# Graph network on one core: edge flags made by GpSimd during the second convolution, denominators summed from bf16 parts

## The edit

Three parts. The flags of all chunks are worked out by GpSimd while the second convolution runs: it loads a chunk's destinations and base, makes the destinations less the base as pairs (`TO`), the run flags (`PEN`, `FRP`, `LASTF`) and the carry flags (`CARRY`), 344 floats per partition, and stores them to HBM (`flags_d`). The attention loads this record in place of the destinations; VectorE makes no flags any more. The denominators are summed with the bf16 one-hots `hotb` instead of the f32 ones, and the weights `ex` are split into three bf16 parts (`exb`): ScalarE makes the first and the second, VectorE the two remainders, and `read_den` adds up three sums. ScalarE makes its second copy between the first and the second of its copies of the turned one-hots.

```diff
+FW = 18 * TILES + TILES + 2
+PEN, FRP, LASTF, CARRY, TO = (slice(i, i + n) for i, n in (
+    (0, 16 * TILES), (16 * TILES, TILES), (17 * TILES, TILES), (18 * TILES, 2), (18 * TILES + 2, TILES)))
...
+            def flag_window(pool, k, u):
+
+                base = pool.value_load(plan_i[0:1, bass.ds(k, 1), 0], min_val=0, max_val=E)
+                pool.dma_start(win_f[:, u], bass.AP(dst_lin.tensor, base, [[TILES, P], [1, TILES + 2]])
+                               ).then_inc(s_wf[u], 16)
+                pool.dma_start(base_f[:, u], bass.AP(plan_d.tensor, k * 2, [[0, P], [1, 2]])).then_inc(s_wf[u], 16)
+
+            def flag_chunk(pool, it, u, first=False):
+
+                k = it * UNROLL + u
+                pool.wait_ge(s_wf[u], (it + 1) * 32)
+                pool.sem_inc(s_gate, 1)
+                if not first:
+                    pool.wait_ge(s_fst[u], it * 16)
+                    pool.sem_inc(s_gate, 1)
+                ch = Chain(pool, s_fp, k * 9 + 2, s_gate)
+                rec, own = flags[:, u], base_f[:, u, 1:2]
+                pool.tensor_scalar(rec[:, TO].bitcast(BF16).rearrange("p (j t) -> p j t", t=2),
+                                   win_f[:, u, 1:TILES + 1].unsqueeze(2).to_broadcast([P, TILES, 2]),
+                                   own, None, ALU.subtract)
+                ch.step(pool.tensor_scalar(dwa[:], win_f[:, u], own, None, ALU.subtract))
+                ch.step(pool.tensor_tensor(same[:], dwa[:, 0:TILES + 1], dwa[:, 1:TILES + 2], ALU.subtract))
+                ch.step(pool.tensor_scalar(same[:], same[:], 0.0, None, ALU.is_equal))
+                ch.step(pool.tensor_scalar(fr[:], dwa[:, 1:TILES + 1], dwa[:, 1:2], None, ALU.is_equal))
+                ch.step(pool.tensor_tensor(cc[:, 1:2], same[:, 0:1], notp0[:], ALU.mult))
+                ch.step(pool.tensor_tensor(cc[:, 0:1], cc[:, 1:2], fr[:, TILES - 1:TILES], ALU.mult))
+                pool.tensor_scalar(rec[:, CARRY], cc[:], -1.0, BIG, ALU.add, ALU.mult)
+                pen = rec[:, PEN].rearrange("p (h j) -> p h j", j=TILES)
+                pool.tensor_scalar(pen[:, :, 1:TILES],
+                                   same[:, 1:TILES].unsqueeze(1).to_broadcast([P, HEADS, TILES - 1]), -1.0, BIG,
+                                   ALU.add, ALU.mult)
+                pool.tensor_scalar(rec[:, FRP], fr[:], -1.0, BIG, ALU.add, ALU.mult)
+                ch.step(pool.tensor_tensor(rec[:, LASTF], same[:, 1:TILES + 1], inner[:], ALU.mult))
+                ch.step(pool.tensor_scalar(rec[:, LASTF], rec[:, LASTF], -1.0, 1.0, ALU.mult, ALU.add))
+                ch.step(pool.memset(pen[:, :, 0:1], -BIG))
+                pool.dma_start(flags_d[bass.ds(k, 1)].rearrange("o p n -> (o p) n"), rec).then_inc(s_fst[u], 16)
+
             LINKS2 = 17
...
+                @block.gpsimd
+                def _(pool):
+                    for k in range(AHEAD):
+                        flag_window(pool, k, k)
+                    pool.memset(inner[:], 1.0)
+                    pool.memset(notp0[:], 1.0).then_inc(s_fp, 1)
+                    pool.wait_ge(s_fp, 1)
+                    pool.affine_select(inner[:], inner[:], pattern=[[1, TILES]], compare_op=ALU.not_equal,
+                                       fill=0.0, base=1 - CAP, channel_multiplier=TILES)
+                    pool.affine_select(notp0[:], notp0[:], pattern=[[0, 1]], compare_op=ALU.not_equal,
+                                       fill=0.0, base=0, channel_multiplier=1).then_inc(s_fp, 1)
+                    pool.wait_ge(s_fp, 2)
+                    n = pool.value_load(niter_i[0:1, 0:1], min_val=UNROLL, max_val=MAXCH // UNROLL)
+                    for u in range(UNROLL):
+                        flag_window(pool, u + AHEAD, (u + AHEAD) % UNROLL)
+                        flag_chunk(pool, 0, u, True)
+                    with pool.Fori(1, n) as it:
+                        for u in range(UNROLL):
+                            flag_window(pool, it * UNROLL + (u + AHEAD), (u + AHEAD) % UNROLL)
+                            flag_chunk(pool, it, u)
+                    for u in range(AHEAD):
+                        flag_chunk(pool, n, u)
+                    for u in range(UNROLL):
+                        pool.wait_ge(s_fst[u], n * 16 + (16 if u < AHEAD else 0))
+                        pool.sem_inc(s_gate, 1)
+
                 @block.vector
...
-            ex = sc("ex", [P, UNROLL, TILES, HEADS])
+            ex = sc("ex", [P, 3, TILES, HEADS])
+            exb = sc("exb", [P, 3, TILES, 3, HEADS], BF16)
+            exr = sc("exr", [P, TILES, HEADS])
...
                 dve.wait_ge(f.rec[u], (it + 1) * 16 * NREC)
-                dve.tensor_scalar(dwa[:], dwin[:, u], cb[:, u, 1:2], None, ALU.subtract)
-                ch.step(dve.tensor_scalar(dwb[:], dwin[:, u, 1:TILES + 1].unsqueeze(2).to_broadcast([P, TILES, 2]),
-                                          cb[:, u, 1:2], None, ALU.subtract))
+                to = rec_f[:, u, TO].bitcast(BF16).rearrange("p (j t) -> p j t", t=2)
                 for g in range(2):
...
                                           [P, HALF, P // 2, 2]),
-                                      dwb[:, g * HALF:(g + 1) * HALF].unsqueeze(2).to_broadcast(
+                                      to[:, g * HALF:(g + 1) * HALF].unsqueeze(2).to_broadcast(
                                           [P, HALF, P // 2, 2]),
                                       ALU.is_equal).then_inc(s_hb, 1)
-
-            def edge_flags(dve, ch):
-
-                ch.step(dve.tensor_tensor(same[:], dwa[:, 0:TILES + 1], dwa[:, 1:TILES + 2], ALU.is_equal))
-                ch.step(dve.tensor_scalar(fr[:], dwa[:, 1:TILES + 1], dwa[:, 1:2], None, ALU.is_equal))
-                ch.step(dve.tensor_tensor(cc[:, 1:2], same[:, 0:1], notp0[:], ALU.mult))
-                ch.step(dve.tensor_tensor(cc[:, 0:1], cc[:, 1:2], fr[:, TILES - 1:TILES], ALU.mult))
-                dve.tensor_scalar(cpk[:, 1:3], cc[:].unsqueeze(2).to_broadcast([P, 2, HEADS]), -1.0, BIG,
-                                  ALU.add, ALU.mult)
-                dve.tensor_scalar(pen[:, :, 1:TILES],
-                                  same[:, 1:TILES].unsqueeze(1).to_broadcast([P, HEADS, TILES - 1]), -1.0, BIG,
-                                  ALU.add, ALU.mult)
-                dve.tensor_scalar(frp[:], fr[:], -1.0, BIG, ALU.add, ALU.mult)
-                ch.step(dve.tensor_scalar(lastf[:], same[:, 1:TILES + 1], -1.0, 1.0, ALU.mult, ALU.add))
-                ch.step(dve.tensor_tensor(lastf[:], lastf[:], endc[:], ALU.max))
...
                 ch.step(dve.tensor_tensor_scan(pre[:].rearrange("p h j -> p (h j)"),
-                                               pen[:].rearrange("p h j -> p (h j)"),
+                                               rec_f[:, u, PEN],
                                                ash[:].rearrange("p h j -> p (h j)"), -BIG, ALU.add, ALU.max))
-                dve.tensor_copy(cpk[:, 0], pre[:, :, TILES - 1]).then_inc(s_cp, 1)
+                dve.tensor_copy(cpk[:], pre[:, :, TILES - 1]).then_inc(s_cp, 1)
...
-            def whole_runs(dve, ch, k):
+            def whole_runs(dve, ch, k, u):
...
                 t = tmp[:, 0:HEADS * TILES].rearrange("p (h j) -> p h j", h=HEADS)
-                ch.step(dve.tensor_tensor(t, frp[:].unsqueeze(1).to_broadcast([P, HEADS, TILES]),
+                ch.step(dve.tensor_tensor(t, rec_f[:, u, FRP].unsqueeze(1).to_broadcast([P, HEADS, TILES]),
                                           over(pb[5][:, 384:384 + HEADS], TILES), ALU.add))
                 ch.step(dve.tensor_tensor(pre[:], pre[:], t, ALU.max))
-                dve.tensor_copy(fl[:, :, HEADS], lastf[:])
+                dve.tensor_copy(fl[:, :, HEADS], rec_f[:, u, LASTF])
                 dve.tensor_tensor(fl[:, :, 0:HEADS].rearrange("p j h -> p h j"), pre[:],
-                                  lastf[:].unsqueeze(1).to_broadcast([P, HEADS, TILES]), ALU.mult).then_inc(s_fl, 1)
+                                  rec_f[:, u, LASTF].unsqueeze(1).to_broadcast([P, HEADS, TILES]), ALU.mult).then_inc(s_fl, 1)
...
                     v = rows[:, a:z, 0:2 * D].rearrange("p j (h c) -> p j h c", h=HEADS)
-                    w = ex[:, u, g * HALF + a:g * HALF + z].unsqueeze(3).to_broadcast([P, z - a, HEADS, HW])
+                    w = ex[:, NUMB[u], g * HALF + a:g * HALF + z].unsqueeze(3).to_broadcast([P, z - a, HEADS, HW])
                     dve.tensor_tensor(v, v, w, ALU.mult).then_inc(s_ms, 1)
+                    if g == 0 and a == 0:
+                        dve.wait_ge(s_xa, k * 2 + 1)
+                        dve.tensor_tensor(exr[:], ex[:, NUMB[u]], exb[:, NUMB[u], :, 0], ALU.subtract).then_inc(s_xd, 1)
+                    elif g == 0:
+                        dve.wait_ge(s_xa, k * 2 + 2)
+                        dve.tensor_tensor(exb[:, NUMB[u], :, 2], exr[:], exb[:, NUMB[u], :, 1],
+                                          ALU.subtract).then_inc(s_xd, 1)
...
```

(80 more changed lines are left out.)

## The program it belongs to

```python
x_norm = _layer_norm(x, gamma, beta)
h = (x_norm @ W).reshape(n_nodes, heads, out_ch)
e = leaky_relu(alpha_s[src] + alpha_d[dst], negative_slope=0.2)
m = segment_max(e, dst, num_segments=n_nodes)
ex = exp(e - m[dst])
denom = segment_sum(ex, dst, num_segments=n_nodes)
a = ex / (denom[dst] + 1e-16)
out = segment_sum(h[src] * a[:, :, None], dst, num_segments=n_nodes) + bias
x_cat = elu(concatenate([out1, out2], axis=-1))
return x + (x_cat @ Wu + bu)
```

## The kernel as it stood

| | |
|---|---|
| median of 3 runs | 1692.8 us |
| the profiled execution's own time | 1678.27 us, its span 1676.5 us |
| busy share of the span | TensorE 86%, weight loads 63%, VectorE 70%, ScalarE 26%, GpSimd 40% |
| 1000 to 1500 us, within the attention: busy of every 100 us | TensorE 92.5 to 95.4, VectorE 82.8 to 85.2, ScalarE 24.4 to 28.1, GpSimd 69.6 to 75.5 |
| granted clock in the same stretch | 0.93 to 0.98 |
| 600 to 760 us, within the second convolution | TensorE 160.0 of 160 us, GpSimd 0 |
| issue of one gather on GpSimd, most often | 0.95 us, with 0.30 us idle ahead of it |
| GpSimd idle, waiting for ring halves that the denominators free, 1000 to 1500 us | 61.9 us in 12 waits |

### One profiled run, no edit

How to read it: one execution, slowest core, us unless ns; L and a number is a source line. 1 busy time by engine, 2 the same in 40 slices (tenths; PEclk the granted TensorE clock), 3 DMA queues, 4 the chain that set the end, 5 groups by cost and what they waited for, 6 DMA issues and landing times.

```text
span 1676.5 us, 33725 instructions
## 1 busy us (share of the span) xinstructions
PE 1442.2 (86%) x11390; PEld 1054.3 (63%) x11390; DVE 1178.7 (70%) x2721; ACT 428.2 (26%) x1038; POOL 664.7 (40%) x777
## 2 busy tenths in 40 slices
PE   3906999999966999998059999899998999899996
PEld 2805888888845888886046666565565656565564
DVE  8658877677732666665066778888788878888874
ACT  1624333433320111111111222232222222123121
POOL 1023222111110000000476567877768676867810
PEclk9957999999987999999568989999999999999998
DMA  7001222222362444432565556655666665665621
GB/s 163 2 4 42 76 76 74 74 77 93 110 155 75 129 130 129 126 127 87 158 187 151 145 148 165 195 165 158 184 172 164 173 178 152 187 172 161 181 77 29
DMA packets 109825, 211.72 MB, mean 126 GB/s; under 512 B 47547, under 2 KB 66860, under 8 KB 109547
## 3 DMA queue, kind: packets, MB, share of 16 engines
q0 software_dynamic: 36000, 121.68, 25.8%
q1 hardware_dynamic: 73712, 88.60, 18.7%
HBM read 170.87 MB, written 39.79 MB: 126 GB/s over the span
## 4 chain that ended last, share of the span: by engine, by line
PE 22%; issue 10%; POOL 7%; DVE 7%; DMA 4%; ACT 1%; SPq 0%; DVEq 0%; POOLq 0%; ACTq 0%
PE bank L1628 11%; POOL ring L1801 7%; PE bank L1609 4%; PE bank L1635 3%; DMA ring<-table,idx 3%; DVE ring L1499 2%; PE bank L1620 1%; PE bank L1649 1%; DMA side_c<-side 1%; DVE pre L1420 1%; PE bank L1588 0%; PE bank L1642 0%; ACT neg L1721 0%; DVE ash L1417 0%; DVE et L1479 0%
## 5 line engine op out<-in xcount | busy, mean ns | idle before, releaser
L1801 POOL DMA_INDIRECT ring<-table,idx x450 | 568.1, 1262 | 229.3 <-issue 141.1
L1628 PE MATMUL bank<-ring,hot 128*125 128x512 f32 x900 | 464.5, 638 | 6.1 <-DVE ring L1499 6.1
L1499 DVE TENSOR_TENSOR ring<-ring,ex 128x1536 f32<-128x1536 f32 (+2 forms) x75 | 249.8, 3358 | 18.7 <-ACT ex L1714 11.7
L833 PE MATMUL bank<-g_one,adj 125*128 125x257 bf16 x1875 | 248.9, 275 | 0.0
L833 PE MATMUL bank<-g_two,adj 125*128 125x257 bf16 x1875 | 218.1, 274 | 21.0 <-DMA g_two<-parts_d 21.0
L1628 PEld LDWEIGHTS bank<-ring,hot 128*125 128x125 f32 x900 | 160.3, 198 | 120.3 <-issue 111.3
L833 PEld LDWEIGHTS bank<-g_two,adj 125*128 125x128 bf16 x1875 | 184.2, 99 | 46.7 <-issue 21.4
L833 PEld LDWEIGHTS bank<-g_one,adj 125*128 125x128 bf16 x1875 | 173.4, 98 | 20.2
L1609 PEld LDWEIGHTS bank<-fl,hot 128*125 128x125 f32 x900 | 119.1, 203 | 40.6 <-issue 40.6
L1721 ACT ACTIVATE neg<-bank,nabT 128x125 f32<-128x125 f32 x100 | 28.2, 366 | 405.5 <-PE bank L1642 405.5
L1817 POOL MEMSET endc<- 128x18 f32 x1 | 0.1, 113 | 312.4 <-POOLq L1264 312.4
(11 more groups left out here) (287 smaller groups left out, 1989.3 us busy)
## 6 DMA issues: line engine op xcount, KB each, us to landing
adj_d<-adj SPq DMA_DIRECT2D x26, 800.0 KB, 4.3
adj<-adj_d SPq DMA_DIRECT2D x26, 800.0 KB, 4.4
self_h<-table SPq DMA_DIRECT2D x29, 257.8 KB
ring<-table,idx POOLq DMA_INDIRECT x450, 4.0
table<-row SPq DMA_DIRECT2D x25, 257.8 KB
parts_d<-stage SPq DMA_DIRECT2D x25, 188.0 KB
side_c<-side SPq DMA_DIRECT2D x29, 132.8 KB
g_two<-parts_d SPq DMA_DIRECT2D x5, 721.9 KB, 15.3
```

Source lines behind the costliest of these rows:

```text
L833: last = pe.matmul(bank[:, 0:w], tile[0:BP, k.slot(0, 2), s], G[g][:, s, lo:lo + w], start=(s == 0 and i == 0), stop=(s == NS - 1 and i == 2))
L1499: dve.tensor_tensor(v, v, w, ALU.mult).then_inc(s_ms, 1)
L1628: pe.matmul(pb[NUMB[u]][0:BP, :], hot[:, q, j], ring[:, q, j * ROW3:j * ROW3 + 2 * D], start=a, stop=z)
L1801: pool.indirect_dma_start(ring[:, q % SLOTS, j * ROW3:(j + 1) * ROW3], None, table3, bass.IndirectOffsetOnAxis(idx[:, u, t:t + 1], 0)).the ...
```

## Timing with the edit

Slower: a run takes 3.1% more time than it did.

The changed kernel takes 1742.7 us (median of 4 runs, 1738.4 to 1745.5) against 1695.2 us before (four runs, 1689.7 to 1714.1); the ratio is 1.031, with a 95% interval of 1.026 to 1.035. It is slower by 3%, where faster by 1.5% was forecast. The profiled execution took 1745.45 us, its span 1744.0 us.

The account below looks back on a forecast made before the run. TensorE, held by the f32 denominators, was taken to bound the segment from `fl` through `to_nodes`. From 1692.8 us, less 33 (30 over 25 chunks, 3 at the start), plus 8 for GpSimd's flags: about 1668 us, between 1630 and 1715.

Parts of the forecast that it names:

- the f32 denominators hold TensorE: In each attention chunk, f32 denominators (2.04 us for nine tiles) delay `to_nodes` after `fl`; bf16 ones save about 2.1 us.
- two subtractions of about 0.46 us each: In VectorE's weighing, two added subtractions over 288 elements cost about 0.46 us each, set against the denominators' saving.
- a gain of 1.2 us a chunk: In the attention loop, denominators' saving less the two subtractions: net 1.2 us a chunk, 30 us in 25 chunks.
- in the other half of a chunk TensorE would wait for the weighed rows and the maxima: The other nine tiles' denominators shorten as much, but TensorE then waits for weighed rows and maxima; no gain counted.
- the flags alone would give nearly nothing: In each attention chunk, VectorE's 2 us of flags come just ahead of its 2.68 us wait, so removing them gains little.
- some 285 us for the flags: In the second convolution, GpSimd's flags for 29 chunks take some 285 us, a tie with the stage; 8 us charged.
- 1.25 was estimated: In GpSimd's flag work, each of three transfer issues per chunk takes 1.25 us, 3.75 us together.
- The 3 us to be saved at the start of the attention: At the attention's start, where flags were made twice, some 3 us are saved.
- The way named for a slower end: GpSimd needs 13 us a chunk, attention starts some 95 us late, kernel about 1755 us; slower overall had chance 0.21.

## Review

### Why the prediction was wrong

The main cause of the slowdown is TensorE's clock. With f32 denominators TensorE was busy 92 to 95 us of every 100 in the attention, and its granted clock stood at 0.93 to 0.98. The bf16 denominators (0.39 us for nine tiles in place of 2.04) opened three waits of about 1 us each within 10 us, for the maxima, the carry and the run ends from VectorE. After them the clock stood at 0.50 for 10 to 14 us in most chunks, over `to_nodes` and `to_edges`, for which VectorE waits. From the end of `fl` to `hp`, which waits for the end of `to_nodes`, one such chunk took 8.3 us, where a full-clock chunk with the waits filled took 6.1; `to_edges` ended 5.6 us after that instead of 3.6. That makes some 4.3 us a chunk, 34.2 us in place of 30. Against the kernel before the mean loss is smaller, 2.7 us a chunk between the profiled executions (34.8 against 32.1) and an estimated 1.9 between the medians (47.5 us over 25 chunks), since that kernel had chunks with waits for rows, and at half clock, of its own.

Filling the three waits with matmuls that nobody reads brought the kernel from 1742.7 to 1697.1 us and the time at half clock from 246 to 105 us (of 780). The bf16 denominators alone, with VectorE making the flags as before, took 1735.0 us with the clock just as low (239 us at half clock), and the flags alone 1690.1 us with 103 us at half clock.

The Trainium skill (TensorE: Matmul & The Clock Gate, section "A second HAM failure mode: psum-queue depth-cycling") describes a clock that swings between its levels where the engine idles briefly but often between groups of matmuls; the waits here, of 0.65 to 1.09 us, fit that, though in this kernel VectorE causes them and not a queue of PSUM banks.

Step by step:

- The prediction took it that the f32 denominators hold TensorE, so that `to_nodes` starts 2.8 us after `fl`, and that about 2.1 us of this can be saved in each chunk. This step failed. The 2.8 us came from one chunk right after a stretch at half clock (0.63 to 0.69), where TensorE was catching up. In 13 of the 25 chunks of the kernel before, `to_nodes` starts 0.6 to 1.0 us after `fl`; in nine it starts 2.3 to 3.0 us after, and in each of these the clock was at half for part of the 15 us before the end of `fl` or during `to_nodes`. At full clock the short denominators save 0.4 us from the end of `fl` to `hp` (6.05 instead of 6.48), not 2.1.
- It charged two subtractions of about 0.46 us each to VectorE's loop. They take 0.45 us each. At full clock and without waits for rows the way from the exponent to the maxima takes 7.55 us instead of 6.77; from `fl` to `hp` it is 0.43 us shorter, from `hp` to the exponent 0.3 us shorter, and the rest is the same. So a chunk takes 29.9 us with the short denominators (waits filled) and 29.5 to 29.8 without: the net of the loop is nothing, where a gain of 1.2 us a chunk was forecast.
- It said that in the other half of a chunk TensorE would wait for the weighed rows and the maxima. It does, but the wait was taken as free. That is the omission behind the wrong sign: the prediction carried no term for what TensorE's idle time does to its clock, though the trace before showed the clock at 0.69, then 0.63, as TensorE stood idle for 3 of 5 us. In the changed kernel this term cost the 4.3 us of such a chunk.
- It said that the flags alone would give nearly nothing, since they leave VectorE ahead of a wait. That is right; with the flags alone the ratio to the kernel before was 1.000 (0.997 to 1.004).
- It gave GpSimd some 285 us for the flags, a tie with the second convolution, and charged 8 us for it. That was a little too dear: a chunk took 8.3 us at the start and about 9 us on average, with 0.53 to 0.64 us for the issue of each transfer where 1.25 was estimated, and the last store was issued 20 us before the stage ended. The attention began 3 us later than before, but not for GpSimd's sake: with the flags alone it began at 803.4 us, 0.7 us earlier than before.
- The 3 us to be saved at the start of the attention did not show: the first `hp` came 52.6 us after GpSimd's first instruction of the stage in the changed kernel, 52.2 us before.
- The way named for a slower end, an attention that starts 95 us late because of GpSimd, did not happen; the kernel is slower by another way.

A smaller term: twice in the attention VectorE waited for nothing the profile shows ahead of the weighing, 6.0 and 6.2 us in the changed kernel and 3.1 us each before. It was not tried by itself.

Two things stay open: why the clock also falls in chunks whose waits are short or filled, and with it the rest of the time at half clock, 79 us in the kernel before and 105 us with the waits filled.

### What to carry to other kernels

Where TensorE is nearly always busy, its busy time is not only a cost: when it gets ahead and waits briefly but often, as here, its clock can fall. So price the waits that a shorter matmul opens, and look at the granted clock in slices of a few microseconds after every such change. Read a loop's slack from several chunks and note the clock just before each; a chunk behind a stretch at half clock shows a lag that others do not have. Here 1.65 us off TensorE, twice a chunk, gave 0.4 us between `fl` and `hp` and nothing on the whole chunk. And look at the granted clock of several executions before a difference between two profiled ones is explained by the change.

### What the runs showed of the hardware

Three waits of about 1 us in 10 us, with TensorE busy in between, were followed by 10 to 14 us at a granted clock of 0.50 in 20 of 20 chunks. With useless work in those waits, which left at most 0.3 us of the second and third, `to_nodes` ran at 0.99 or 1.00 in 20 of 24 chunks, against three of 24 without it. This was not expected from waits so short. It is no full rule: in one chunk of the kernel before, waits of 2.92 and 0.97 us (up to 1070.0 and 1075.8 us) left the clock at 1.00.

A gather by GpSimd lasts 0.95 us in most cases, and at most 1.4 us, when VectorE does not weigh rows beside it. Of the 45 gathers that started during a weighing in the trace before, 42 ended 0.8 us after VectorE's instruction (1065.6 us after 1064.8, and 1075.8 after 1075.0) and lasted up to 5.3 us; of the 28 that started just before a weighing did, 26 took 0.95 us. The Trainium skill (SBUF — State Buffer, section "Who interferes with whom") states that a VectorE instruction with two inputs in SBUF contends with a GpSimd instruction that reads SBUF; the weighing has both inputs in SBUF, and the trace agrees.
